# Feed-forward buffers laid over the attention buffers of one transformer layer, and first weight loads cut by columns

### What does this kernel compute?

```python
def attn(x):                                     # x: (4, 8192, 1024) float32
    Q, K, V = [(x @ W.T).reshape(b, s, 16, 64) for W in (Wq, Wk, Wv)]
    scores = einsum('bshd,bstd->bsht', Q, K) / 8     # head against head, per token
    out = einsum('bsht,bstd->bshd', softmax(scores), V).reshape(b, s, 1024)
    return out @ Wfc.T

def ffn(x):                                      # int weights / 127, hidden size 3072
    h = silu(x @ wg.T) * (x @ wu.T)
    return h @ wd.T

x = x + attn(layernorm(x))
x = x + ffn(layernorm(x))
```

### Which lines change?

Both phases become one block of instructions for each engine; the barrier between them goes. The attention buffers are declared in another order, their allocation is closed (`att.close()`), and the feed-forward buffers are then declared over the same SBUF and PSUM space. Each load or write into such a place waits for the last use of the attention buffer under it. The sync engine queues the feed-forward loads within its attention work: 12 tiles of gate and up weights at slot (7, 0), 8 more at (7, 1), two more and the down weights after the last attention unit, two at the end. TensorE's order of products stays as it was: all of attention, then the feed-forward block.

At the front, each of the four attention weights is loaded in two halves by columns instead of by rows, each half with a semaphore of its own. In the first period V is computed for its first 512 columns over all four row tiles, then for the other 512; tiles 2 and 3 of V are held in `xn2s`, and the four pairs of V stores are queued behind the loads of x tiles 4 and 5. GpSimd queues all 24 gate-and-up casts first and then the 24 down casts.

```diff
+    def v_chunk(s, r):
+        return (r % 4, r // 4) if s == 0 else (r // 2, r % 2)
...
+        def v_buf(s, b):
+            if s == 0 and b >= 2:
+                return xn2s[b - 2][:].rearrange("p a b -> p (a b)")
+            return Vn[b % 2][:]
...
+        att.close()
+        wgu = [fb(f"wgu{h}", [128, 2, 1024]) for h in range(20)]
+        x2 = [fb(f"x2s{i}", [128, 4, 1024]) for i in range(2)]
+        hT = [fb(f"hT{h}", [128, 512]) for h in range(16)]
...
                 def store_v(s, b):
-                    sy.wait_ge(s_pjev, 24 * s + 2 * b + 2)
+                    sy.wait_ge(s_pjev, 24 * s + (2 * b + 2 if s else b + 5))
...
-                store_v(0, 0)
-                store_v(0, 1)
-                sy.wait_ge(s_w[1], 32)
+                sy.wait_ge(s_w[3], 16)
                 load_x(4)
                 load_x(5)
-                store_v(0, 2)
-                store_v(0, 3)
+                for b in range(4):
+                    store_v(0, b)
                 load_x(6)
                 load_v2(0)
...
+                    if (s, k) == (7, 0):
+                        sy.wait_ge(s_pj, 24 * 8)
+                        sy.wait_ge(s_wgu, 16 * 24)
+                        load_x2(0)
+                        for h in range(12):
+                            load_wgu(h)
+                    if (s, k) == (7, 1):
+                        sy.wait_ge(s_S, 2 * 56)
+                        for h in range(12, 20):
+                            load_wgu(h)
+                        load_x2(1)
+                sy.wait_ge(s_AV, NU)
+                for h in (20, 21):
+                    load_wgu(h)
+                sy.wait_ge(s_wdc, 16 * 24)
+                sy.wait_ge(s_S, 2 * NU)
+                for i in range(4):
+                    load_wds(i)
+                sy.wait_ge(s_fc, 2 * NT)
+                for i in (4, 5):
+                    load_wds(i)
                 store_xn2(31)
...
+                sy.wait_ge(s_xT, 2 * NT)
+                sy.wait_ge(s_T, NU)
+                for h in (22, 23):
+                    load_wgu(h)
...
                 def qkv(q):
-                    if q in (0, 8, 16):
-                        t.wait_ge(s_w[q // 8], 32)
+                    if q in (0, 4, 8, 12, 16, 20):
+                        t.wait_ge(s_w[q // 4], 16)
...
                 def evict_qkv(q):
                     if r < 8:
-                        n = 2 * s + r // 4
-                        if n:
-                            a.wait_ge(s_v2st[r // 2 % 2], 32 * n)
-                        a.copy(Vn[r // 2 % 2][:, (r % 2) * 512:(r % 2 + 1) * 512],
+                        b, half = v_chunk(s, r)
+                        if s:
+                            a.wait_ge(s_v2st[b % 2], 32 * (2 * s + b // 2))
+                        a.copy(v_buf(s, b)[:, half * 512:(half + 1) * 512],
                                pJ[q % 2][:]).then_inc(s_pjev, 1)
...
                     for half in range(2):
-                        gp.dma_start(WS[:, 4 * half:4 * half + 4, :],
-                                     src[:, 4 * half:4 * half + 4, :]).then_inc(s_w[i], 16)
+                        gp.dma_start(WS[:, :, half * 512:(half + 1) * 512],
+                                     src[:, :, half * 512:(half + 1) * 512]
+                                     ).then_inc(s_w[2 * i + half], 16)
...
-                    if slot >= 2 and casts < 24 and 5 * casts <= 2 * (slot - 2):
-                        gp.dma_start(d_wgu[:, casts], wgu_in[:, casts]).then_inc(s_wgu, 16)
-                        gp.dma_start(d_wd[:, casts], wd_in[:, casts]).then_inc(s_wdc, 16)
+                    while casts < 48 and slot >= (2 + 5 * casts // 3 if casts < 24
+                                                  else 43 + 5 * (casts - 24) // 6):
+                        h = casts % 24
+                        if casts < 24:
+                            gp.dma_start(d_wgu[:, h], wgu_in[:, h]).then_inc(s_wgu, 16)
+                        else:
+                            gp.dma_start(d_wd[:, h], wd_in[:, h]).then_inc(s_wdc, 16)
                         casts += 1
-    barrier()
```

More of the change, by code:

```diff
@@ L124, in build_program, with ps @@
         e_ = ph.enter_context
+        att = ExitStack()
         def sb(name, shape, dt=BF16):
-            return e_(nc.sbuf_tensor(name, shape, dt))
-        ident = sb("ident", [128, 128])
-        c_eps = sb("c_eps", [128, 1], F32)
-        WqS = sb("WqS", [128, 8, 1024])
-        WkS = sb("WkS", [128, 8, 1024])
-        WvS = sb("WvS", [128, 8, 1024])
+            return att.enter_context(nc.sbuf_tensor(name, shape, dt))
+        def ps(name, shape, dt):
+            return att.enter_context(nc.psum_tensor(name, shape, dt))
+        WvS = sb("WvS", [128, 8, 1024])
+        WkS = sb("WkS", [128, 8, 1024])
+        WqS = sb("WqS", [128, 8, 1024])
+        QT, KT = [None, None], [None, None]
+        QT[0] = sb("QT0", [128, 64, 128])
+        KT[0] = sb("KT0", [128, 64, 128])
+        xnT = [sb(f"xnT{i}", [128, 8, 512]) for i in range(2)]
+        V2 = [sb("V2_0", [128, 64, 64]), None]
+        xt = [sb(f"xt{i}", [128, 1024], F32) for i in range(2)]
+        Vn = [sb(f"Vn{i}", [128, 1024]) for i in range(2)]
+        V2[1] = sb("V2_1", [128, 64, 64])
+        QT[1] = sb("QT1", [128, 64, 128])
+        KT[1] = sb("KT1", [128, 64, 128])
         WfS = sb("WfS", [128, 8, 1024])
[L137 to L140, removed]
         xr = [sb(f"xr{i}", [128, 1024], F32) for i in range(3)]
@@ L143, in build_program @@
         xn2s = [sb(f"xn2s{i}", [128, 8, 128]) for i in range(2)]
-        Vn = [sb(f"Vn{i}", [128, 1024]) for i in range(2)]
-        V2 = [sb(f"V2_{i}", [128, 64, 64]) for i in range(2)]
         A = [sb(f"A{i}", [128, 8, 128]) for i in range(2)]
@@ L148, in build_program @@
         OT = [sb(f"OT{i}", [128, 8, 128]) for i in range(2)]
+        ident = sb("ident", [128, 128])
+        c_eps = sb("c_eps", [128, 1], F32)
         nmx = [sb(f"nmx{i}", [128, 8], F32) for i in range(2)]
@@ L160, in build_program, with fb, fp @@
         mk = sb("mk", [128, 2, 128])
[L162 to L167, removed]
+        def v_buf(s, b):
+            if s == 0 and b >= 2:
+                return xn2s[b - 2][:].rearrange("p a b -> p (a b)")
+            return Vn[b % 2][:]
+        pJ = [ps(f"pJ{i}", [128, 512], F32) for i in range(2)]
+        pF = ps("pF", [128, 512], F32)
+        pS = ps("pS", [128, 8, 128], F32)
+        pT = ps("pT", [128, 8, 128], BF16)
+        pO = ps("pO", [128, 8, 8, 8], F32)
+        pX = ps("pX", [128, 8, 128], BF16)
+        att.close()
+        def fb(name, shape, dt=BF16):
+            return e_(nc.sbuf_tensor(name, shape, dt))
+        wgu = [fb(f"wgu{h}", [128, 2, 1024]) for h in range(20)]
+        x2 = [fb(f"x2s{i}", [128, 4, 1024]) for i in range(2)]
+        hT = [fb(f"hT{h}", [128, 512]) for h in range(16)]
+        sg = [fb(f"sg{i}", [128, 512]) for i in range(2)]
+        hT += [fb(f"hT{h}", [128, 512]) for h in range(16, 18)]
+        wgu += [fb(f"wgu{h}", [128, 2, 1024]) for h in range(20, 22)]
+        wds = [fb(f"wds{i}", [128, 4, 1024]) for i in range(6)]
+        hT += [fb(f"hT{h}", [128, 512]) for h in range(18, 24)]
+        wgu += [fb(f"wgu{h}", [128, 2, 1024]) for h in range(22, 24)]
+        yt = [fb(f"yt{i}", [128, 1024], F32) for i in range(4)]
+        pG, pU, pD = [None, None], [None, None], [None] * 4
+        def fp(name):
+            return e_(nc.psum_tensor(name, [128, 512], F32))
+        pG[0], pU[0] = fp("pG0"), fp("pU0")
+        pD[0] = fp("pD0")
+        pG[1], pU[1] = fp("pG1"), fp("pU1")
+        pD[1:] = [fp(f"pD{i}") for i in (1, 2, 3)]
         def s_(name):
@@ L173, in build_program @@
         s_const = s_("const")
-        s_w = [s_(f"w{i}") for i in range(4)]
+        s_w = [s_(f"w{i}") for i in range(8)]
         s_xl = [s_(f"xl{i}") for i in range(2)]
@@ L201, in build_program @@
         s_bn = s_("bn")
+        s_gul = [e_(nc.semaphore(f"gul{h}")) for h in range(24)]
+        s_wdl = [e_(nc.semaphore(f"wdl{i}")) for i in range(6)]
+        s_x2 = [e_(nc.semaphore(f"x2l{i}")) for i in range(2)]
+        s_x1l = [e_(nc.semaphore(f"x1l{i}")) for i in range(4)]
+        s_gate = e_(nc.semaphore("gate"))
+        s_up = e_(nc.semaphore("up"))
+        s_silu = e_(nc.semaphore("silu"))
+        s_h = e_(nc.semaphore("h"))
+        s_down = e_(nc.semaphore("down"))
+        s_y = e_(nc.semaphore("yadd"))
+        s_yst = [e_(nc.semaphore(f"yst{i}")) for i in range(4)]
         with nc.Block() as blk:
@@ L205, in _, with load_wgu, load_wds, load_x2 @@
             def _(sy):
+                def load_wgu(h):
+                    sy.dma_start(wgu[h][:], d_wgu[:, h]).then_inc(s_gul[h], 16)
+                def load_wds(i):
+                    sy.dma_start(wds[i][:], d_wd[:, 4 * i:4 * i + 4]).then_inc(s_wdl[i], 16)
+                def load_x2(s):
+                    for i in range(2):
+                        sy.wait_ge(s_x2st[i], 32 * (s + 1))
+                    if s < 2:
```

(201 more changed lines are left out.)

### What does the profiler show before the change?

The page is one execution under the profiler, slowest core; times in us unless marked ns, Lnnn a source line. Parts: engine busy times, 40 slices in busy tenths (PEclk is TensorE's granted clock), DMA queues, the critical chain, the costliest instruction groups (busy, mean ns, idle before and its releaser), DMA issues.

```text
span 1686.9 us, 27304 instructions; the slowest of 8 cores (1679.3 to 1686.9 us)
## 1 busy us (share of the span) xinstructions
PE 1580.8 (94%) x9216; PEld 766.1 (45%) x9216; DVE 585.5 (35%) x1411; ACT 571.4 (34%) x1730; POOL 106.9 (6%) x127
## 2 busy tenths in 40 slices
PE   4479999999999975799999999999999999999998
PEld 1135555555555543344444444444444444444443
DVE  1026776776766676111111121111111121111211
ACT  2258787787877753110110110110110110110110
POOL 2011121111211101000000000000000000000000
PEclk9689999999999988899999999999999999999999
DMA  9737669777687532971201202102102102102001
GB/s 181 130 94 165 165 167 197 166 192 157 176 192 147 137 113 94 298 251 50 75 0 54 73 0 63 63 1 74 52 1 76 50 1 75 50 1 81 20 1 50
DMA packets 117638, 165.87 MB, mean 98 GB/s; under 512 B 73728, under 2 KB 73728, under 8 KB 115712
## 3 DMA queue, kind: packets, MB, share of 16 engines
q1 hardware_dynamic: 106368, 136.86, 27.7%
q0 software_dynamic: 11136, 27.27, 10.4%
HBM read 140.51 MB, written 69.21 MB: 124 GB/s over the span
## 4 chain that ended last, share of the span: by engine, by line
PE 59%; DMA 0%; SPq 0%; DVE 0%; issue 0%; DVEq 0%
PE pG L709 20%; PE pU L715 20%; PE pD L728 20%; DMA wgu_s<-d_wgu 0%; SPq L663 0%; DVE yt L760 0%; DVEq L759 0%; SPq L678 0%
## 5 line engine op out<-in xcount | busy, mean ns | idle before, releaser
L740 ACT ACTIVATE sg<-pG 128x512 bf16<-128x512 f32 x192 | 114.6, 597 | 834.6 <-PE pG L709 834.6
L709 PE MATMUL pG<-x2s,wgu_s 128*128 128x512 bf16 x1536 | 364.5, 380 | 13.9 <-DMA wgu_s<-d_wgu 13.9
L715 PE MATMUL pU<-x2s,wgu_s 128*128 128x512 bf16 x1536 | 363.1, 379 | 0.0
L728 PE MATMUL pD<-wd_s,hT 128*128 128x512 bf16 x1536 | 332.8, 379 | 0.0
L752 DVE SCALAR_TENSOR_TENSOR hT<-pU,sg 128x512 bf16<-128x512 f32 x192 | 132.7, 691 | 550.5 <-PE pU L715 527.4
L709 PEld LDWEIGHTS pG<-x2s,wgu_s 128*128 128x128 bf16 x1536 | 150.6, 98 | 196.0 <-issue 15.8
L715 PEld LDWEIGHTS pU<-x2s,wgu_s 128*128 128x128 bf16 x1536 | 150.4, 98 | 181.7 <-issue 0.8
L728 PEld LDWEIGHTS pD<-wd_s,hT 128*128 128x128 bf16 x1536 | 150.3, 98 | 181.2
L459 ACT ACTIVATE A<-pS,nmx 128x128 bf16<-128x128 f32 x512 | 179.8, 377 | 38.4 <-DVE nmx L528 37.3
L322 PE MATMUL pJ<-WvS,xnT 128*128 128x512 bf16 x512 | 125.3, 395 | 33.3 <-ACT Vn L433 28.5
L760 DVE SCALAR_TENSOR_TENSOR yt<-pD,yt 128x512 f32<-128x512 f32 x64 | 44.2, 691 | 287.3 <-PE pD L728 287.3
(11 more groups left out here) (42 smaller groups left out, 820.7 us busy)
## 6 DMA issues: line engine op xcount, KB each, us to landing
xr<-x SPq DMA_DIRECT2D x34, 512.0 KB, 6.5
d_x<-xr SPq DMA_DIRECT2D x32, 512.0 KB, 6.7
yt<-d_x SPq DMA_DIRECT2D x32, 512.0 KB, 3.2
y<-yt SPq DMA_DIRECT2D x32, 512.0 KB, 3.7
xt<-x SPq DMA_DIRECT2D x30, 512.0 KB, 5.4
d_wgu<-wgu POOLq DMA_DIRECT2D x24, 512.0 KB, 7.6
wgu_s<-d_wgu SPq DMA_DIRECT2D x24, 512.0 KB, 18.5
d_V<-Vn SPq DMA_DIRECT2D x64, 128.0 KB, 5.6
```

The source lines that it names most:

```text
L709: mm = t.matmul(pG[h % 2][:], wgu[:, h, 0, j * 128:(j + 1) * 128], x2[s % 2][:, :, j * 128:(j + 1) * 128], start=(j == 0), stop=(j == 7))
L715: mm = t.matmul(pU[h % 2][:], wgu[:, h, 1, j * 128:(j + 1) * 128], x2[s % 2][:, :, j * 128:(j + 1) * 128], start=(j == 0), stop=(j == 7))
L728: mm = t.matmul(pD[n % 4][:], hT[:, k, tb * 128:(tb + 1) * 128], wds[:, k, half * 512:(half + 1) * 512], start=(k == 0), stop=(k == 23))
L740: a.activation(sg[i % 2][:], pG[i % 2][:], AF.Silu, bias=0.0, scale=DEQ).then_inc(s_silu, 1)
```

### How fast was the old version?

| what | before |
|---|---|
| time, median of 3 runs (lowest, highest) | 1692.14 us (1689.51, 1730.96) |
| profiled execution: its own time, and its span on the slowest core | 1688.44 us, 1686.9 us |
| spans of the 8 cores | 1679.3 to 1686.9 us |
| TensorE (PE) busy | 1580.8 us, 94% |
| VectorE (DVE), ScalarE (ACT), GpSimd (POOL) busy | 35%, 34%, 6% |
| DMA moved | 165.87 MB, mean 98 GB/s |
| chain that ended last: PE pG, pU, pD | 20% + 20% + 20% |

### What did the forecast say?

TensorE, busy nearly all the time from the first feed-forward product, was taken as the bound, so only an earlier start counts: minus 13.9, minus 14 and plus 4 us, sum minus 24, giving 1668 us, range 1652 to 1687.

### Did it help?

The kernel needs nearly the same time, 0.19% less.

The changed kernel takes 1689.3 us (median of 20 runs) against 1692.1 us before: 0.9981 of the time before, 95% interval 0.9973 to 0.9989. The profiled execution has a span of 1689.5 us on its slowest core, which is now core 0 (it took 1686.2 us before); core 4, the slowest before, went from 1686.9 to 1686.5 us.

A forecast was written before the change was run, and what follows sets the result against it.

The forecast's parts named there:

- plus 4 us: Last attention period: an xr load waits behind the second batch of early weights, landing near 642 to 648 us; cost 4 us.
- the middle of the forecast: Last attention period: the delayed xr load was forecast to land near 642 to 648 us.
- The prediction's way to the other side: Column-half loads slow, front gains nothing; queued loads delay xr and x1 stores, 20 us against 14 gained; ends near 1698 us.
- The joint: Between attention and feed-forward: TensorE's 13.87 us wait for the first gate weights was to vanish, minus 13.9 us.
- The front: First period: four buffers end TensorE's 28.19 us stall for V's stores; 12 to 16 us come through, minus 14 us.
- tile 6 of x would be queued near 72 us: At the front: the load of x tile 6, queued at 85.66 us before, was estimated at about 72 us.

### Why was the prediction wrong?

**The main cause of the small gain** is the backlog of early weight loads. In the last attention period the sync engine queues 20 weight tiles and two x2 blocks, 12.6 MB, ahead of the load of `xr` tile 28 (`xr` holds the tiles of x to which the attention output is added), and VectorE stands for that load, 20.2 us on core 0, 17.8 us on core 4 and 16.2 to 20.2 us over the eight cores. With the same loads spread two tiles to a slot the wait is gone and the kernel takes 0.987 of the time before instead of 0.998; with the same loads queued by GpSimd at the same two places it takes 0.989, with the DMA engines as full.

**The step that failed: which load stands behind the batch, and when it is needed.** VectorE does 64 residual additions, two for each of the 32 row tiles, each behind the load of its tile of `xr`. The prediction had the mechanism: an `xr` load held behind the second batch of weights, landing at 642 to 648 us (the residual behind it started at 642.30 us on core 0 and at 639.23 on core 4). It put the cost at plus 4 us, because it took the load issued at 612.43 us of the kernel before and the residual at 642.14. These two belong together, but to tile 29. The program's first `xr` load behind the batch is tile 28's: counted back from tile 31's load at 640.36 us, the last one, it is the one issued at 599.46 us. Counted back from the last of the 64 residuals, at 664.78 us, the residual at 642.14 is no. 58, the first of tile 29; tile 28's first, no. 56, ran at 628.18 us. These are the rows of the sync engine's `xr` loads and of VectorE's residuals, core 4 of the kernel before:

```profile
599.46 0.54 SPq L225 DMA_DIRECT2D xr<-x  x1
...
626.39 0.54 SPq L225 DMA_DIRECT2D xr<-x  x1
...
640.36 0.54 SPq L225 DMA_DIRECT2D xr<-x  x1
...
628.18 0.67 DVE L564 TENSOR_TENSOR xr<-pF,xr 128x512 f32<-128x512 f32 x1
634.86 0.68 DVE L564 TENSOR_TENSOR xr<-pF,xr 128x512 f32<-128x512 f32 x1
...
649.12 0.68 DVE L564 TENSOR_TENSOR xr<-pF,xr 128x512 f32<-128x512 f32 x1
655.22 0.67 DVE L564 TENSOR_TENSOR xr<-pF,xr 128x512 f32<-128x512 f32 x1
659.12 0.69 DVE L564 TENSOR_TENSOR xr<-pF,xr 128x512 f32<-128x512 f32 x1 [1.07 <-PE pF L364]
661.95 0.69 DVE L564 TENSOR_TENSOR xr<-pF,xr 128x512 f32<-128x512 f32 x1
664.78 0.69 DVE L564 TENSOR_TENSOR xr<-pF,xr 128x512 f32<-128x512 f32 x1 [2.14 <-PE pF L364]
```

The rows of 612.43 us (tile 29's load) and 642.14 us (no. 58) are the ones left out. The wrong tile is 14.0 us of the term. Another 6.7 us are the lead that the rest of the change had brought, which the prediction did not subtract from the moment of need: on core 4 tile 28's first residual would have run at 621.5 us. In the other direction, the load landed there some 6 us before the middle of the forecast. The prediction's way to the other side did have a wait of 20 us for `xr` in it, but together with a front that gains nothing; the first came, the second did not.

**The joint**, the 13.87 us for which TensorE stood between the phases for the first gate weights, was forecast to go, and it went: there is no idle time before the first gate product, and from the last residual to that product the changed kernel takes 14.3 us less on core 0 and 12.9 us less in the mean of the eight cores.

**The front** was forecast at 14 us and is about 9: with the change of the front alone the kernel took 0.9946 of the time before. That tile 6 of x would be queued near 72 us was right (71.58), and its statistics ran 14.1 us earlier (77.23 instead of 91.35 us, core 0). But the next period's products need tiles 4 to 7, and the sync engine holds tile 7 behind the load of V, which waits for the last V store to land (75.90 us). Tile 7's load moved from 87.61 to 76.32 us on core 0, 11.3 us, and 8.4 us of it are left at the first residual. Part of that loss goes with TensorE's granted clock behind its long wait: in the 13 us from tile 7's statistics on it read 0.63, against 0.87 in the kernel before; on core 4 it read 0.61 in both kernels, and there 10.9 us at tile 7's load became 11.2 us at the first residual. The 28 us stall for V's buffers became a 25 us wait for tile 6.

**One term was missing.** The change also reorders GpSimd's casts of the integer weights, all gate-and-up tiles first instead of gate-and-up and down tiles in turn. With that order two stretches in which V stores and casts meet, from residual 12 to 15 and from 45 to 48, take longer: together 6.8 us on core 0 of the changed kernel, 4.3 on core 4, and 2.6 in the mean of the eight cores. The later stretch takes 25.7 to 26.2 us on every core of the three kernels with the old order and 25.7 to 32.7 in the three with the new one (means of 25.7 to 25.9 against 27.2 to 28.3); for the earlier one the two groups overlap more. That the casts slow the V stores there is a reading of ScalarE's longest wait for such a store in the second half of attention (on core 0 4.7 to 6.3 us with the new order, 1.5 to 2.7 with the old one); it was not shown apart. By times the worth of the order is not settled: with the loads spread, going back to the old casts gave 0.985 instead of 0.987, and the intervals overlap. That 0.985 is close to the forecast, which was 0.986 of the time before, but it comes of other terms: a front of 9 us instead of 14, and no cost in the last period.

The terms on core 0: the front gained 8.4 us and the joint 14.3 (6.0 us from the last residual to the first gate product instead of 20.3); 6.8 were lost in the stretches with V stores, 18.6 to the backlog (39.4 us from residual 54 to 57 instead of 20.8) and 1.5 behind it. So the first gate product came 4.2 us later, and the span of this core is 3.3 us longer; that of core 4 is 0.4 us shorter. In the mean of the eight cores the gains are 8.3 and 12.9 us and the losses 2.6, 17.4 and 1.2, so the first gate product came 0.1 us earlier. Over all runs the slowest core was 0.2% faster.

The Trainium skill (DMA: Bandwidth & Descriptors, "Queues, rings and completion order") says that each DMA engine takes turns between the queues it has work for and consumes a queue's descriptors in ring order. The traces agree: with weights and `xr` in one queue the residual waited 20.2 us, with the weights in GpSimd's it waited for no load (core 0), at the same DMA share of about 1.0. The same page of the Trainium skill ("Rules for kernel authors") says that spreading DMAs over the issuing engines brings no bandwidth; here, too, the rate stayed at 295 to 324 GB/s against 305 to 343, and what it brought was an earlier issue and landing of the transfer that was needed first.

### What carries over to other kernels?

An early load is not free, even while the DMA engines have room (a share of 0.21 to 0.33 in the last period of the kernel before): in one queue the small transfers behind it are issued and land later, here by up to the length of the whole batch (12.6 MB; at the 334 GB/s of the kernel before, an estimate of 38 us). Spread such loads, or give them a queue of their own. When a wait is priced from a repeated row, count the repetitions to the one that is meant, from the end of the loop or by its waits, and move the moment of need by what the rest of the change gains.

### What did the runs show of the hardware?

Full DMA engines and a stalled kernel are two things: at a share of 0.98 to 1.01 from 610 to 650 us the attention period ran at its old pace (20.8 us from residual 54 to 57 on core 0, as before) when the weights were in GpSimd's queue. While TensorE stood idle behind the backlog in the changed kernel, the granted clock read 0.50 (630 to 640 us), the lower of its two levels, 1.2 GHz; in the last period of the kernel before, with TensorE busy 5.0 to 7.2 us of each 10 (600 to 650 us), it read 0.67 to 0.96.
